# Attention pass of a macaron block: four tiles in flight, new bank map, new engine orders

**Trace summary.** How to read it: one execution, slowest core, us unless ns; L and a number is a source line. 1 busy time by engine, 2 the same in 40 slices (tenths; PEclk the granted TensorE clock), 3 DMA queues, 4 the chain that set the end, 5 groups by cost and what they waited for, 6 DMA issues and landing times.

```text
span 3252.5 us, 121459 instructions
## 1 busy us (share of the span) xinstructions
PE 2821.8 (87%) x52828; PEld 1977.6 (61%) x52828; DVE 1937.7 (60%) x5299; ACT 943.7 (29%) x1634; POOL 1230.4 (38%) x1608
## 2 busy tenths in 40 slices
PE   7998788898898988888988889898888888999857
PEld 6786456566666656665656556665666665666643
DVE  6776446565666656666655556565656665665625
ACT  5775122222222222222222222222222221222210
POOL 2221344344444433434434434444434443444400
PEclk9999889999999999999999999999999999999978
DMA  6341122121212222222212212121222222122167
GB/s 217 93 155 40 34 55 56 49 56 32 54 49 56 56 55 56 56 56 56 55 44 56 56 49 53 32 55 49 56 56 56 56 56 54 51 51 55 49 221 279
DMA packets 365983, 225.05 MB, mean 69 GB/s; under 512 B 277584, under 2 KB 294032, under 8 KB 365456
## 3 DMA queue, kind: packets, MB, share of 16 engines
q1 hardware_dynamic: 356240, 200.51, 22.6%
q10 hardware_dynamic: 9216, 16.78, 1.4%
HBM read 125.49 MB, written 74.97 MB: 62 GB/s over the span
## 4 chain that ended last, share of the span: by engine, by line
PE 50%; DVE 32%; issue 10%; DMA 3%; SPq 2%; POOL 1%; ACT 1%; DVEq 0%; POOLq 0%; ACTq 0%
DVE blk L1828 12%; DVE blk L1830 12%; PE psum L787 8%; PE psum L961 5%; PE psum L870 4%; PE psum L941 4%; PE psum L918 4%; PE psum L888 4%; PE psum L928 4%; PE psum L832 3%; DMA xin<-in_L_attn_x_dram 3%; PE psum L855 2%; PE psum L901 2%; PE psum L989 2%; PE psum L781 2%
## 5 line engine op out<-in xcount | busy, mean ns | idle before, releaser
L787 PE MATMUL psum<-w_kvqg,xnT 128*128 128x512 f32 x1536 | 727.4, 607 | 5.4 <-issue 2.3
L1372 POOL TENSOR_TENSOR sm<-sm,half 128x1 f32<-128x1 f32 (+1 forms) x384 | 517.6, 1348 | 482.0 <-DVE sm L1855 201.2
L1828 DVE TENSOR_TENSOR blk<-blk 128x30 f32<-128x30 f32 (+14 forms) x960 | 376.0, 392 | 85.5 <-issue 53.7
L787 PEld LDWEIGHTS psum<-w_kvqg,xnT 128*128 128x128 f32 x1536 | 270.7, 191 | 256.0 <-issue 228.8
L1830 DVE TENSOR_TENSOR blk<-blk 128x30 f32<-128x30 f32 (+14 forms) x960 | 379.7, 395 | 33.0
L1406 POOL TENSOR_SCALAR sm<-sm 128x1 f32<-128x1 f32 x64 | 14.5, 226 | 771.0 <-DVE sm L1738 771.0
L832 PEld LDWEIGHTS psum<-xnT,w_kvqg 128*128 128x128 f32 x2048 | 289.8, 224 | 17.3 <-issue 17.3
L832 PE MATMUL psum<-xnT,w_kvqg 128*128 128x128 f32 x2048 | 300.2, 309 | 0.0
L961 PE MATMUL psum<-w_out,gate 128*128 128x512 f32 x512 | 268.5, 649 | 2.9 <-issue 1.6
L1846 DVE STREAM_TRANSPOSE st<-psum 128x128 f32<-128x128 f32 x256 | 80.8, 316 | 275.6 <-PE psum L941 275.2
L1202 ACT ACTIVATE xn<-xc,sm 128x512 f32<-128x512 f32 x64 | 52.0, 813 | 654.3 <-POOL sm L1410 654.3
(11 more groups left out here) (271 smaller groups left out, 4841.9 us busy)
## 6 DMA issues: line engine op xcount, KB each, us to landing
blk<-n_scratch SPq DMA_DIRECT2D x64, 512.0 KB, 4.9
xin<-in_L_attn_x_dram SPq DMA_DIRECT2D x96, 256.0 KB, 2.9
n_scratch<-nn SPq DMA_DIRECT2D x64, 256.0 KB, 3.3
xh<-xc SPq DMA_DIRECT2D x64, 256.0 KB, 2.5
e_scratch<-blk SPq DMA_DIRECT2D x32, 512.0 KB, 2.6
E<-e_scratch SPq DMA_DIRECT2D x64, 256.0 KB, 4.3
x_scratch<-xh SPq DMA_DIRECT2D x62, 256.0 KB, 4.5
rxn<-in_L_attn_x_dram SPq DMA_DIRECT2D x32, 256.0 KB, 2.8
```

The source lines that it names most:

```text
L787: last = mm(dst, xnT[b][:, k * P:(k + 1) * P], w_kvqg[:, (k * 4 + m) * D:(k * 4 + m + 1) * D], start=(k == 0), stop=(k == KC - 1))
L1372: return g.tensor_tensor(dst, a, half[:, 0:n], ALU.pow)
L1828: own(tt(o, Y[:, 0:rows, s_:s_ + 1].to_broadcast([P, rows, cols]), N[:, s_:s_ + 1, s_ + 1:CH].to_broadcast([P, rows, cols]), ALU.mult))
```

**Old kernel.**

| what | value |
| --- | --- |
| the profiled execution's own time / its span | 3254.53 us / 3252.5 us |
| TensorE busy, its weight loads busy | 2821.8 us (87%), 1977.6 us (61%) |
| VectorE, ScalarE, GpSimd busy | 1937.7 us (60%), 943.7 us (29%), 1230.4 us (38%) |
| chain that ended last: TensorE, VectorE, issue | 50%, 32%, 10% |
| instructions | 121459 |
| granted TensorE clock, whole span | 0.94 of full |

**Task.**

```python
def block(x):                                   # x: (2, 4096, 512) float32
    x = x + 0.5 * slot_ffn(layernorm(x))
    x = x + attn(layernorm(x))
    return x + 0.5 * slot_ffn(layernorm(x))

def attn(x):                                    # 16 heads of 32
    q, k = l2_normalize(heads(x @ Wq)), l2_normalize(heads(x @ Wk)); v = heads(x @ Wv)
    a, b = sigmoid(x @ Wa + ba), sigmoid(x @ Wb + bb)
    for t in range(4096):                       # a state of 32x32 for each head
        error = v[t] - state @ k[t]
        state = a[t] * state + b[t] * outer(k[t], error)
        y[t] = state @ q[t]
    return (rmsnorm(y, g_norm) * silu(x @ Wg)) @ Wo

def slot_ffn(x):                                # 64 slots, top 8 of them per token
    logits = (gelu(concat(x, slot_mean) @ w1.T + b1) @ w2.T + b2) / (abs(tau) + 0.1)
    alpha = scattered softmax(top_k(logits, 8))
    S = gru(alpha.T @ x / alpha.sum(), slots)
    return (alpha @ (S @ wv.T + bv)) @ wo.T + bo
```

**Change tried.** The slot sums no longer gather in a PSUM bank over all tiles: ScalarE copies them out for each tile and GpSimd adds them in SBUF. The alpha/beta projection and the value projection become one product in two pieces (32 + 256 and 256 columns). The couplings, the readings and the inverse's products go through two half banks with a semaphore each. The decay of the chunks is formed by 4 products instead of 32. The gate is a Silu on ScalarE instead of a Tanh there and a product on VectorE. Clamps move to GpSimd, and the mean of y to ScalarE. Projections come in quarters, the values of two tiles are kept, every PSUM bank is given anew, and a step now works on four tiles, so that there is one step more.

```diff
-        ffn_at = [banks(0, 1), banks(1, 1)]
-        xT_at = [banks(4, 1), banks(1, 1)]
...
-        gram_at = [banks(3, 2), banks(5, 2)]
-        uw_at = [banks(1, 2), banks(4, 2)]
-        lg_at = [banks(1, 1)[:, 0:NS], banks(2, 1)[:, 0:NS]]
...
+        ffn_at = [banks(2, 1), banks(7, 1)]
+        xT_at = [banks(0, 1), banks(0, 1)]
...
+        lg_at = [banks(3, 1)[:, 0:NS], banks(5, 1)[:, 0:NS]]
+        slot_at = banks(4, 1)
+        gram_at = [[banks(4, 1), banks(1, 1)], [banks(6, 1), banks(5, 1)]]
+        uw_at = [[banks(7, 1), banks(2, 1)], [banks(1, 1), banks(0, 1)]]
...
-            def ab(n, b):
-                pe.wait_ge(S["xnT"], both(n, b))
...
-            def proj_v(n, b, part):
+            def proj_va(n, b, part):
...
+                last = project(b, W_AB, 2 * H + D // 2, va_at[b][:, 0:2 * H + D // 2], (2 * part, 2 * part + 1))
...
+            def proj_vb(n, b, part):
...
+                last = project(b, W_V + D // 2, D // 2, vb_at[b][:, 0:D // 2], (2 * part, 2 * part + 1))
...
-                for b in range(B):
-                    for h in range(H):
-                        last = mm(q32(cum_at, h % NC, (6 + b) * H + h // NC * NC, NC),
-                                  gla[:, b * H + h:b * H + h + 1].to_broadcast([P, HD]),
-                                  chunk[:, 0:P:CH], start=False, stop=True, skip_group_check=True)
+                for hq in range(NC):
+                    last = mm(q32(cum_at, hq, 6 * H, 2 * H), ones[:, 0:HD], glx[:, hq * 2 * H:(hq + 1) * 2 * H],
+                              start=False, stop=True, skip_group_check=True)
...
             def logits(n, b):
                 pe.wait_ge(S["hT"], both(n + NT, b))
-                if b == 0:
-                    free((n + 2, (S["x1"], both(n + 2, 1))), (n, (S["yv"], both(n, 1))))
...
+            def slot_copy(n):                                    # ScalarE
+                sc.wait_ge(S["slot_ps"], both(n, 1))
+                since(S["sla"], n - 1)
+                act(slt[:, :], slot_at, ACT.Copy).then_inc(S["slc"], 1)
+            def slot_add(n):                                     # GpSimd
+                pl.wait_ge(S["slc"], n)
+                since(S["sla"], n - 1)
+                g.tensor_tensor(slotacc[:, 0:D], slotacc[:, 0:D], slt[:, :], ALU.add).then_inc(S["sla"], 1)
...
-            def gate_of(n, b):                                   # VectorE
-                stt(gate[b][:, :], tnh[b][:, :], 1.0, g_at[b], ALU.add, ALU.mult).then_inc(S["gate"], 1)
+            def gate_of(n, b):                                   # ScalarE
+                act(gate[b][:, :], g_at[b], ACT.Silu).then_inc(S["gate"], 1)
...
-            def step_dve(p, q, r):
+            def step_dve(p, q, r, s):       # each call only where its tile exists; the order is:
+                # key_turn(q,1) gates_beta(q) chunk_kept(r,0) state(r,0,0) query_scale(q,1) state(r,0,1) query_turn(q,1)
+                # state(r,0,2) last_weights(s,1) coupling(q,0,0) state(r,0,3) gated(r,0) reading(q,0,0) coupling(q,1,0)
+                # coupling(q,0,1) reading(q,0,1) coupling(q,1,1) second_sum(r,0) last_moments(r,0) reading(q,1,0..1)
+                # chunk_kept(r,1) invert(q,1..4) state(r,1,0) invert(q,4..7) state(r,1,1) first_sum(p,0) state(r,1,2)
+                # first_moments(p,0) state(r,1,3) gated(r,1) invert(q,7..13) second_sum(r,1) last_moments(r,1)
+                # invert(q,13..22) first_sum(p,1) invert(q,22..25) first_moments(p,1) invert(q,25..31) key_sums(p,0)
+                # query_sums(p,0) gates_in(p) last_top(r,0..1) key_scale(p,0) key_sums(p,1) query_scale(p,0)
+                # key_turn(p,0) gates_decay(p) key_scale(p,1) last_weights(r,0) query_turn(p,0) query_sums(p,1)
-            def step_pe(p, q, r):
+            def step_pe(p, q, r, s):        # likewise:
+                # dec(q,0) chain(r,0,0) apply_uw(r,1,3) chain(r,0,1) gram(q,0,2) chain(r,0,2) dec(q,1) chain(r,0,3)
+                # gram(q,0,3) gram(q,1,0..1) out_proj(r,0,0..1) gram(q,1,2..3) y_norm(r,0) qe_T(r,1) apply_gy(r,1,0..1)
+                # out_proj(r,0,2..3) apply_gy(r,1,2..3) slots(s) cum(q) proj_g(q,0,0) chain(r,1,0) proj_g(q,0,1)
+                # chain(r,1,1) ffn(p) proj_g(q,1,0) chain(r,1,2..3) last_xT(r,0) proj_g(q,0,2) out_proj(r,1,0..2)
+                # y_norm(r,1) alpha_T(s) out_proj(r,1,3) proj_g(q,0,3) first_xT(p,0) proj_g(q,1,1) proj_vb(q,1,0)
+                # proj_q(p,0,0) proj_vb(q,1,1) proj_q(p,0,1) proj_g(q,1,2) last_xT(r,1) hidden(r,0,0) proj_k(p,0,0)
+                # proj_q(p,0,2) proj_k(p,0,1) proj_g(q,1,3) hidden(r,0,1) proj_vb(p,0,0) proj_k(p,0,2) proj_va(p,0,0)
+                # proj_q(p,0,3) proj_va(p,0,1) proj_k(p,0,3) first_xT(p,1) proj_vb(p,0,1) hidden(r,1,0) proj_k(p,1,0)
+                # proj_va(p,1,0..1) hidden(r,1,1) proj_k(p,1,1..2) logits(r,0) proj_k(p,1,3) logits(r,1)
+                # apply_uw(q,0,0..3) qe_T(q,0) proj_q(p,1,0) apply_gy(q,0,0) proj_q(p,1,1) apply_gy(q,0,1)
+                # apply_uw(q,1,0) proj_q(p,1,2) apply_uw(q,1,1) proj_q(p,1,3) apply_gy(q,0,2..3) apply_uw(q,1,2)
+                # gram(p,0,0..1)
-            for t in range(1, NT + 3):
-                step_pe(*[t - k if 1 <= t - k <= NT else None for k in range(3)])
+            for t in range(1, NT + 4):
+                step_pe(*[t - k if 1 <= t - k <= NT else None for k in range(4)])
```

More of the change, by code:

```diff
@@ L119, in build @@
         gt = sb("gt", 28 * H)
+        slt = sb("slt", D)
+        glx = sb("glx", NC * B * H)
+        vk3 = [vk[b][:, :].rearrange("p (m h e) -> p m h e", m=3, h=H) for b in range(B)]
         def heads(t, n=1):
@@ L538, in early_loads @@
                     sp.wait_ge(hold_in[b], 16 * NT)
-                for name in ("xn", "ssq", "d33", "gate"):
+                for name in ("xn", "ssq", "d33"):
                     sp.wait_ge(S[name], both(NT, 1))
@@ L546, in drain_loads @@
             def drain_loads():
-                sp.wait_ge(y1_turn, NC * both(NT, 1))
+                for b in range(B):
+                    sp.wait_ge(y1_turn[b], NC * NT)
                 for g in range(3):
@@ L793, in proj_k @@
                     pe.wait_ge(S["xnT"], both(n, b))
[L794 to L797, removed]
+                    if b == 0:
+                        free((n - 1, (S["vb"], both(n - 1, 1))))
+                last = project(b, W_K, D, k_at[b], (part,))
+                if part == KC - 1:
                     last.then_inc(S["k_ps"], 1)
@@ L825, in proj_g @@
                     if b == 0:
-                        free((n, (S["pt"], both(n, 1))))
+                        free((n - 1, (S["qg"], both(n - 1, 1))))
                     else:
[L828 to L834, removed]
+                        free((n, (S["e4"], n)))
+                for k in range(KC):
+                    at = k * WK + W_G + part * P
+                    last = mm(g_at[b][:, part * P:(part + 1) * P], w_all[:, at:at + P], xnT[b][:, k * P:(k + 1) * P],
+                              start=(k == 0), stop=(k == KC - 1))
+                if part == KC - 1:
                     last.then_inc(S["g_ps"], 1)
@@ L869, in gram @@
+                if piece == 2:
+                    if b == 0:
+                        free((n, (S["draw"], both(n, 0))))
+                    else:
+                        free((n - 1, (S["qg"], both(n - 1, 0))))
+                stand_alone(pe)
+                for h in range(piece * NC, (piece + 1) * NC):
+                    at = (h - part * H // 2) * 2 * HD
                     for c in range(NC):
-                        last = mm(q32(gram_at[b], c, h * 2 * HD, 2 * HD), q32(kqT[b], c, h * 2 * HD, HD),
+                        last = mm(q32(gram_at[b][part], c, at, 2 * HD), q32(kqT[b], c, h * 2 * HD, HD),
@@ L887, in apply_uw @@
+                if piece == 2:
+                    if b == 0:
+                        free((n + 1, (S["va"], both(n + 1, 0))), (n - 1, (S["rxnT"], both(n - 1 + NT, 1))))
+                    else:
+                        free((n + 1, (S["kn"], both(n + 1, 1))), (n - 1, (S["ysq"], both(n - 1, 1))))
+                stand_alone(pe)
+                for h in range(piece * NC, (piece + 1) * NC):
+                    at = (h - part * H // 2) * 2 * HD
                     for c in range(NC):
-                        last = mm(q32(uw_at[b], c, h * 2 * HD, 2 * HD), q32(E[b], c, h * HD, HD), q32(vk[b], c, h * 2 * HD, 2 * HD),
-                                  start=True, stop=True)
@@ L1010, in step_pe @@
                 if r is not None:
-                    last_xT(r, 0)
+                    chain(r, 0, 2)
                 if q is not None:
+                    dec(q, 1)
+                if r is not None:
+                    chain(r, 0, 3)
+                if q is not None:
+                    gram(q, 0, 3)
+                    gram(q, 1, 0)
+                    gram(q, 1, 1)
+                if r is not None:
+                    out_proj(r, 0, 0)
+                    out_proj(r, 0, 1)
```

(171 more changed lines are left out.)

646 lines of the change are left out of this document (285 added, 361 removed).

**Effect.** Faster: a run takes 3.5% less time than it did.

The kernel after took 3161.99 us (median of 4, 3153.24 to 3164.94) against 3274.27 us: ratio 0.9653, 95% interval 0.9632 to 0.9673. The forecast was 3050 us; about half of the forecast gain came, and the time lies inside the range.

A forecast was written before the change was run, and what follows sets the result against it. The prediction took TensorE in program order, plus one long wait at the logits, as the bound. 5.8 + 2.0 + 1.7 + 0.5 - 2 = 8 us over 32 tiles is 256, less 20: about 3037, forecast 3050 us, range 2945 to 3220.

The forecast's parts named there:

- The wait at the logits bounds the tile, 5.8 us of it should go, with the clock behind it: TensorE's wait at the logits for the second batch's first sum, behind VectorE's inversion: 5.8 us a tile should go.
- The clock gives back most of 2.5 us: TensorE's granted clock, 0.50 for 5 us after the logits wait: most of 2.5 us a tile back, summed as 2.0.
- Joining alpha and beta with the values gains 1.7 us: Joined products on TensorE replace separate ones of 1.95 us a tile; 32 columns carried at 0.2 us, gain 1.7 us.
- The chunk decays gain 0.5 us: Chunk decay products on TensorE drop from 32 to 4: a gain of about 0.5 us a tile.
- More switches, semaphores and in-order waits cost 2 us: More switches between 32-row and 128-row products, semaphores and in-order waits from the new order: a cost of 2 us a tile.
- The gate's move and the silu cost nothing on the path: VectorE busy 47.6 and ScalarE 20.9 of 88 us, so the gate's new place and the silu cost no path time.
- The extra step: One more step of filling or draining over the whole run: a cost of 20 us.

**Why the prediction was half right.**

**The main cause.** The kernel became faster, 3274.27 to 3161.99 us, ratio 0.9653, because in the new arrangement of stages, banks and orders the inversion on VectorE hardly sets the length of a tile any more, and not because TensorE has less to do. Before the change, leaving out 4.3 us of inversion a tile shortened it by 4.5 us (ratio 0.9555); after the change by 0.8 us (0.9577 against 0.9653). This is so although the inversion itself became longer: its first to last instruction took 25.6 us before and takes 35.2 us after, in the tile shown here, mostly because other VectorE work now stands between its pieces.

The kernel before, then the kernel after:

```profile
1593.50 0.19 DVE L1828 TENSOR_TENSOR blk<-blk 128x30 f32<-128x30 f32 x1 [1.51 <-issue]
...
1618.87 0.21 DVE L1830 TENSOR_TENSOR blk<-blk 128x30 f32<-128x30 f32 x1
```
```profile
1627.33 0.15 DVE L1928 TENSOR_TENSOR blk<-blk 128x30 f32<-128x30 f32 x1 [0.51 <-issue]
...
1662.31 0.21 DVE L1930 TENSOR_TENSOR blk<-blk 128x30 f32<-128x30 f32 x1
```

Of the 3.7 us that a tile became shorter, 1.7 us are idle time of TensorE, 1.7 us are its clock, and 0.3 us are less work. With the inversion cut short in both, the kernels take the same time to within their intervals (3117.10 and 3115.50 us), so at that length of the inversion the rest of the change shows no net gain. Which part of the change freed the inversion was not taken apart. One part is needed: with the second batch's first sum and its moments alone put back behind the inversion, the kernel took 3371.96 us in its one run, more than the kernel before. Nor is the inversion wholly off the path: TensorE still waited for its result, E, four times in twelve tiles, 2.8 us in all.

**"The wait at the logits bounds the tile, 5.8 us of it should go, with the clock behind it": this step failed.** The wait did go, from 63.9 us in 1000 us to none at the logits, but TensorE's idle time fell by only 1.7 us a tile, from 10.4 to 8.7. The reading error was to take the last wait on TensorE for the bound. Two ways lead from the end of the inversion to its application on TensorE: one by the first sum, the logits and the work behind them, the other by DRAM and E. The first was the later by about 1.5 us only, as these lines of the trace before show.

```profile
1619.90 1.94 PE L989 MATMUL psum<-w2T,hT 128*128 128x64 f32 x8 [5.51 <-DVE xc L1730]
...
1622.51 1.54 SPq L519 DMA_DIRECT2D E<-e_scratch  x2
...
1628.46 1.99 PE L888 MATMUL psum<-vk,E 32*32 32x64 f32 x128
```
```profile
L519 SPq DMA_DIRECT2D E<-e_scratch x2: 371/674/977, 1622.5 to 1623.1; - x2
...
DMA to landing us min/median/max: 3.7/4.1/4.5
```

The inversion ended at 1619.1 us, E landed at about 1627 and was asked for at 1628.5, so taking away a wait of 5.8 us ahead of that point can't bring the application forward by more than about 1.5 us. Runs bear this out. With the late sum and its moments alone moved ahead in the old kernel, the logits' wait fell to 1.6 us in 1000 us, another of 70.8 us appeared at the next transposition, and the kernel became 1.5% slower. With the top-8 searches and the first key sums moved ahead too, TensorE stood 3.6 us in each tile for the landing of E, and the kernel was 4.8% slower.

**What the idle time of the kernel after consists of.** Per tile, from the waits of 1000 us: 1.7 us at the chain for turned states that stand between pieces of the inversion, 0.5 for the first sum, 0.4 for xn, 0.2 for E, 0.2 for the norm, and 5.4 us put down to issue where it was 4.4. Counted in the same way the wait at the logits was 5.6 us a tile (63.9 us over 1000 / 87.3 tiles). Idle time in other places grew from 4.8 to 8.7 us and ate 3.9 of these 5.6 us. What the wait at the chain alone is worth stayed open: with one turned state put ahead of two steps of the inversion, the wait moved to other links (20.6 us for 20.8) and did not go.

**"The clock gives back most of 2.5 us": somewhat too high.** The granted clock in the steady part went from 0.95 to 0.98. Weighted with the busy time in windows of half a microsecond, the lower clock cost 3.5 us a tile before and 1.8 us after, so 1.7 us came back. It still falls after the new wait at the chain: 0.50 in the 3 us behind it, as the windows of the kernel after show.

```profile
1620.00:1634.00 14.00, 11.75 (x243) 7.89 (x243) 9.24 (x20) 2.17 (x4) 6.52 (x12) 1.00 0.46 158
1636.50:1639.50 3.00, 3.00 (x16) 2.90 (x14) 2.90 (x7) 1.09 (x2) 2.38 (x6) 0.50 0.02 5
1640.00:1650.00 10.00, 10.00 (x54) 7.16 (x53) 9.19 (x19) 4.71 (x8) 4.15 (x8) 1.00 0.07 27
```

That the array falls to 1.2 GHz after it has stood idle is what the Trainium skill says in "TensorE: Matmul & The Clock Gate", section "What's actually happening"; the trace agrees, with 0.50 behind this wait and 1.00 in the stretches on either side.

**"Joining alpha and beta with the values gains 1.7 us": too high.** In the kernel before the values took 16 passes of 0.4745 us (256.7 us / 541 passes of 512 columns, the row below) and alpha and beta 1.9 us a tile, 9.5 together; the joined product's pieces of 288 and 256 columns take 102.4 / 12 = 8.5 us, so 1.0 us went. With the alpha and beta products computed once more in the new kernel, the time grew by 1.1 us a tile. **"The chunk decays gain 0.5 us"**: 0.69 became 0.28 us a tile, 0.4.

```profile
L787 PE MATMUL psum<-w_kvqg,xnT 128*128 128x512 f32 x541 | 256.7, 607 | 0.4 <-DVE xc L1730 0.4
```

**"More switches, semaphores and in-order waits cost 2 us": this term was too small.** The work side of it is about 1 us: passes of the key and query products, 512 columns wide, went from 0.4745 to 0.507 us (194.7 / 384), 1.0 us a tile for 32 of them. Taken at full clock, TensorE's busy time went from 76.9 - 3.5 = 73.4 us to 74.9 - 1.8 = 73.1 us a tile, so of the 1.4 us that the joined products and the decays saved 1.1 us were spent again. That the finer pieces are the reason was not tried. The waiting side is the 3.9 us above. Together the term came to 5.0 us, and with it the sum of the terms as measured is 5.6 + 1.7 + 1.0 + 0.4 - 5.0 = 3.7 us a tile where 8 us were forecast. That the time still lies inside the range owes something to luck: the largest term was misread, and the range was wide enough to hold half of the gain.

**"The gate's move and the silu cost nothing on the path": nothing in the runs speaks against it**, though it was not tried alone. ScalarE now loads a table five times a tile instead of four, 1283 ns each, the figure that the Trainium skill gives in "ScalarE: Activation LUTs", section "What ACT_TABLE_LOAD costs". The extra step, put at 20 us, cost about 1 us: the 31 tiles from the first to the last output pass of the first part became 102.2 us shorter and the whole span 101.1 us.

**What to carry to other kernels.**

A wait that ends last on the busiest engine is not yet a bound: follow the engine on to its next input that depends on the same releaser (here E, which landed about 1.5 us ahead of use), and count at most the smaller slack as gain. To learn whether a stage sets the time, shorten that stage by a known amount: here 4.3 us less gave 4.5 us before the change and 0.8 us after it. Such a run says that the stage counts, not by which of its followers, so the holds behind it have to be moved as well. Taking one hold away only moved the wait to the next here; what helped was to change stages, banks and orders together, and no run tells what each of them gave.

**What the runs showed of the hardware.**

**Waits put down to issue go with transfers of instructions.** They fall mostly on runs of 32x32 products (couplings, turns, chains): of 49.9 us in 1000 us before all but 2.4 us, of 64.1 us after all but 8.2 us. That is 4.4 us a tile before and 5.4 us after, at nearly the same work, and the largest single part of TensorE's idle time. They come in the middle of a run for which the profile shows no releaser, as after 60 of 64 coupling products at 1601 us in the kernel after:

```profile
1600.29 1.08 PE L880 MATMUL psum<-kqT 32*32 32x64 f32 x60
1603.46 0.30 PE L880 MATMUL psum<-kqT 32*32 32x64 f32 x4 [2.10 <-issue]
```

The DMA view of 1600.5 to 1604.5 us, in 40 slices, has one transfer there, on the queue that carries instructions, in the third slice:

```profile
GB/s 0 0 164 0 0 0 0 0 0 0 0 0 0 0 0 0 0 0 0 0 0 0 0 0 0 0 0 0 0 0 0 0 0 0 0 0 0 0 0 0
q8 instruction: 1, 0.02, 2.0%
```

In both traces every one of these waits between 1200 and 2200 us, 45 before and 54 after, ended 2.2 to 3.2 us after such a transfer had started. The queue had 148 and 147 transfers in that time, so the stretches from 2.2 to 3.2 us behind a transfer make up at most 15% of it. Over the whole kernel before it made 420 transfers for 105,656 products and weight loads, some 252 for each, and in a run of 32x32 products 120 of these took 1.08 us. At that rate one transfer's worth lasts about 2.3 us (an estimate from these figures), about as long as it took from the start of a transfer to the end of a wait. So TensorE most likely waits here for its own instructions; no run varied them to prove it.

**VectorE slows beside GpSimd.** Steps of the inversion that ran beside a GpSimd operation on 128x512 elements took about 1.06 us, where the same shape took 0.33 us without one. In the tile of the kernel before that starts at 1593.5 us this struck five instructions and made up some 3.6 of the 25.6 us of inversion.

```profile
1596.78 1.11 POOL L1470 TENSOR_TENSOR qa<-qs,gt 128x512 f32<-128x512 f32 x1 [1.57 <-ACT gt L1245]
```
```profile
1597.02 1.06 DVE L1828 TENSOR_TENSOR blk<-blk 128x168 f32<-128x168 f32 x1
...
1614.87 0.33 DVE L1828 TENSOR_TENSOR blk<-blk 128x168 f32<-128x168 f32 x1
```

The inversion's two lines took 755.7 us of VectorE before and 814.1 us after, 1.8 us a tile more, at the same instructions. Since the inversion was worth its full length before the change, keeping these GpSimd operations clear of it might have gained time there; no run tried it.
